# The value bias' products moved behind the set-up's projections, into the queries' banks

## The edit

The key bias now comes second and the value bias third. The key bias' row product stands behind the second query projection, its columns between the third and fourth. The value bias' row product stands in front of the first score block (p0), its columns in front of the product mt, and both write the two PSUM banks of the queries (`ps_o`) in place of the projections' (`ps_a`). The first key and value blocks wait for two biases in place of three.

```diff
 SET_UP = {
-    "PE": "x0 x1 x2 x3 bias0 t0 t1 col0 q0 t2 t3 q1 t4 t5 bias2 q2 q3 col2 bias1 t6 t7 col1 v0 k0 t8 t9 k1 t10 "
-          "t11 v1 t12 t13 v2 t14 t15 k2 k3 u30 u31 p0 u32 p1 u33 p2 m00 p3 m01 p4 m02 p5 m03 p6 m10 p7 m11 p8 m12 p9 "
-          "m13 p10 m20 p11 m21 p12 m22 p13 m23 p14 p15 mt s",
-    "ACT": "x0 x1 x2 x3 fold0 bias0 t0 t1 col0 q0 t2 t3 fold1 fold2 q1 bias2 q2 t4 col2 t5 q3 bias1 t6 t7 col1 v0 "
-           "k0 t8 t9 k1 t10 t11 v1 t12 t13 t14 v2 t15 k2 k3 v3 n0 n1 n2 mt s",
+    "PE": "x0 x1 x2 x3 bias0 t0 t1 col0 q0 t2 t3 q1 bias1 t4 t5 q2 col1 q3 t6 t7 v0 k0 t8 t9 k1 t10 "
+          "t11 v1 t12 t13 v2 t14 t15 k2 k3 u30 u31 bias2 p0 u32 p1 u33 p2 m00 p3 m01 p4 m02 p5 m03 p6 m10 p7 m11 p8 m12 p9 "
+          "m13 p10 m20 p11 m21 p12 m22 p13 m23 p14 p15 col2 mt s",
+    "ACT": "x0 x1 x2 x3 fold0 bias0 t0 t1 col0 q0 t2 t3 fold1 fold2 q1 bias1 t4 t5 q2 col1 q3 t6 t7 v0 "
+           "k0 t8 t9 k1 t10 t11 v1 t12 t13 t14 v2 t15 k2 k3 v3 bias2 n0 n1 n2 col2 mt s",
...
-        BIASES = (0, 2, 1)
+        BIASES = (0, 1, 2)
+
+        def bias_bank(n):
+
+            return (ps_o if n == 2 else ps_a)
...
-                nc.scalar.activation(bias_row[n], ps_a[0][0:1, :], ACT.Copy).then_inc(row_out, 1)
+                nc.scalar.activation(bias_row[n], bias_bank(n)[0][0:1, :], ACT.Copy).then_inc(row_out, 1)
...
-                if n:
+                if n == 1:
                     pe.wait_ge(row_out, n)
+                if n == 2:
+                    pe.wait_ge(q_out, NG)
...
-                            pe.wait_ge(bias_out, 3)
+                            pe.wait_ge(bias_out, 2)
```

More of the change, by code:

```diff
@@ L653, in bias_columns_out @@
                 act.wait_ge(col_mm, n + 1)
-                nc.scalar.activation((qbias, kbias, vbias)[i][:, :], ps_a[1][:, NG * n:NG * (n + 1)], ACT.Copy,
+                nc.scalar.activation((qbias, kbias, vbias)[i][:, :], bias_bank(n)[1][:, NG * n:NG * (n + 1)], ACT.Copy,
                                      scale=A_SCALE if i == 2 else 1.0).then_inc(bias_out, 1)
@@ L783, in bias_in_a_row @@
                 pe.wait_ge(w_in[i], 16)
-                if n:
+                if n == 1:
                     pe.wait_ge(row_out, n)
+                if n == 2:
+                    pe.wait_ge(q_out, NG)
                 for c in range(NC):
-                    last = nc.tensor.matmul(ps_a[0][0:1, :], vectors[:, 2 + min(i, 1), c:c + 1], w_raw[i][:, c, :],
+                    last = nc.tensor.matmul(bias_bank(n)[0][0:1, :], vectors[:, 2 + min(i, 1), c:c + 1], w_raw[i][:, c, :],
                                             start=(c == 0), stop=(c == NC - 1))
@@ L796, in bias_columns @@
                 for g in range(NG):
-                    last = nc.tensor.matmul(ps_a[1][:, NG * n + g:NG * n + g + 1], bias_row[n][:, P * g:P * (g + 1)],
+                    last = nc.tensor.matmul(bias_bank(n)[1][:, NG * n + g:NG * n + g + 1], bias_row[n][:, P * g:P * (g + 1)],
                                             t.ident[0:1, 0:1], start=True, stop=True)
```

## The program it belongs to

```python
xn = _layer_norm(x, g1, b1)
cn = _layer_norm(context, g2, b2)
q = (xn @ Wq.T).reshape(B, Tx, HEADS, HEAD_DIM)
k = (cn @ Wk.T).reshape(B, Tc, HEADS, HEAD_DIM)
v = (cn @ Wv.T).reshape(B, Tc, HEADS, HEAD_DIM)
scores = jnp.einsum('bqhs,bkhs->bhqk', q, k) / np.sqrt(HEAD_DIM)
attn = jax.nn.softmax(scores, axis=-1)
out = jnp.einsum('bhqk,bkhs->bqhs', attn, v).reshape(B, Tx, C)
return out @ Wo.T + bo
```

## Baseline

| what | before |
|---|---|
| median of 3 runs | 962.93 us (961.67 to 963.45) |
| the profiled execution | 962.6 us |
| its span | 960.7 us |
| TensorE matmuls busy | 887.9 us, 92% of the span |
| VectorE busy | 673.4 us, 70% |
| ScalarE busy | 528.8 us, 55% |
| GpSimd busy | 388.8 us, 40% |
| TensorE busy, 28 to 36 us and 36 to 44 us | 7.49 and 8.00 us of 8.00 |
| TensorE busy, 76 to 84 us and 84 to 92 us | 6.64 and 6.01 us of 8.00 |

### Profiler output for the unedited kernel

How to read it: one execution, slowest core, us unless ns; L and a number is a source line. 1 busy time by engine, 2 the same in 40 slices (tenths; PEclk the granted TensorE clock), 3 DMA queues, 4 the chain that set the end, 5 groups by cost and what they waited for, 6 DMA issues and landing times. The chain is left out here.

```text
span 960.7 us, 24410 instructions
## 1 busy us (share of the span) xinstructions
PE 887.9 (92%) x10317; PEld 599.4 (62%) x10317; DVE 673.4 (70%) x1022; ACT 528.8 (55%) x811; POOL 388.8 (40%) x294
## 2 busy tenths in 40 slices
PE   5998999999999999999999999997786579999995
PEld 2464765766765867756767657663444377777772
DVE  7765687656688555678655565665778767999992
ACT  3643354565354564444564544551476448999892
POOL 1130766345566345656444544554330031221112
PEclk9999999999999999999999999998887779999998
DMA  9354121452221342211333202216502828999993
GB/s 340 106 154 116 36 67 38 118 145 68 57 59 43 80 126 73 68 39 43 87 118 94 62 23 52 68 24 249 213 2 88 313 96 325 411 401 400 403 356 44
DMA packets 48453, 134.66 MB, mean 140 GB/s; under 512 B 9893, under 2 KB 11813, under 8 KB 44493
## 3 DMA queue, kind: packets, MB, share of 16 engines
q1 hardware_dynamic: 45354, 126.81, 39.3%
q0 software_dynamic: 2800, 6.04, 3.1%
q10 hardware_dynamic: 192, 0.26, 0.1%
HBM read 95.03 MB, written 11.31 MB: 111 GB/s over the span
## 5 line engine op out<-in xcount | busy, mean ns | idle before, releaser
L465 POOL TENSOR_TENSOR acc_pool<-acc_pool,pT 128x1024 f32<-128x1024 f32 x90 | 211.8, 2354 | 146.1 <-ACT pT L737 144.5
L737 ACT ACTIVATE pT<-ps_s 128x1024 f32<-128x1024 f32 x124 | 126.7, 1022 | 208.8 <-PE ps_s L921 208.8
L571 DVE TENSOR_REDUCE mpart<-ps_b 128x1 f32<-128x512 f32 x256 | 174.6, 687 | 84.0 <-PE ps_b L901 82.4
L885 PE MATMUL ps_a<-wv_hi,cT_hi 128*128 128x128 f16 x1024 | 184.4, 220 | 0.4 <-ACT kbias L654 0.4
L887 PE MATMUL ps_a<-wv_hi,cT_lo 128*128 128x128 f16 x1024 | 183.3, 219 | 0.0
L886 PE MATMUL ps_a<-wv_lo,cT_hi 128*128 128x128 f16 x1024 | 183.2, 219 | 0.0
L566 DVE TENSOR_TENSOR k_lo<-k_f,k_hi 128x512 f16<-128x512 f32 x64 | 72.2, 1129 | 63.5 <-ACT k_hi L710 63.5
L885 PEld LDWEIGHTS ps_a<-wv_hi,cT_hi 128*128 128x128 f16 x1024 | 99.8, 97 | 11.8 <-issue 11.3
L886 PEld LDWEIGHTS ps_a<-wv_lo,cT_hi 128*128 128x128 f16 x1024 | 100.2, 98 | 5.6
L901 PE MATMUL ps_b<-k_stack,q_stack 101*128 101x512 f16 x256 | 96.9, 382 | 3.7 <-DMA k_stack<-k_lo 3.2
L887 PEld LDWEIGHTS ps_a<-wv_hi,cT_lo 128*128 128x128 f16 x1024 | 99.8, 97 | 0.0
(11 more groups left out here) (277 smaller groups left out, 1831.4 us busy)
## 6 DMA issues: line engine op xcount, KB each, us to landing
w_raw<-in_w SPq DMA_DIRECT2D x30, 2048.0 KB, 14.2
raw<-in_context SPq DMA_DIRECT2D x16, 1024.0 KB, 5.9
k_stack<-k_hi SPq DMA_DIRECT2D x252, 64.0 KB, 2.0
k_stack<-k_lo SPq DMA_DIRECT2D x128, 64.0 KB, 2.0
slots_in<-a_zeros SPq DMA_DIRECT2D x1, 3855.0 KB, 12.8
rows_in<-slots_in SPq DMA_DIRECT2D x15, 257.0 KB, 12.3
q_stack<-k_stack SPq DMA_DIRECT2D x12, 128.0 KB, 2.3
x_sb<-in_x SPq DMA_DIRECT2D x2, 512.0 KB, 4.3
```

Source lines behind the costliest of these rows:

```text
L465: nc.gpsimd.tensor_tensor(acc_pool[:, :], pT[:, 0, :] if p == 1 else acc_pool[:, :], pT[:, p % PT, :], ALU.add).then_inc(pool_add, 1)
L571: nc.vector.tensor_reduce(mpart[:, j, kb:kb + 1], bank_at(step)[:, :], AX.X, ALU.max).then_inc(p1_max, 1)
L737: nc.scalar.activation(pT[:, p % PT, :], scores(w, p)[:, :], ACT.Exp, scale=SM_SCALE).then_inc(exp_done, 1)
L885: nc.tensor.matmul(to, cT_hi[:, c, keys], t.wv_hi[:, c, col], start=(c == 0), stop=False)
```

## On the chip

Run time stayed within half a per cent, down by 0.38%.

| | before | after |
|---|---|---|
| median of 22 runs | 962.94 us (955.96 to 966.52) | 958.96 us (952.95 to 962.61) |
| span of the profiled execution | 960.7 us | 955.5 us |
| TensorE matmuls busy | 887.9 us, 92% | 885.5 us, 93% |
| VectorE busy | 673.4 us, 70% | 673.2 us, 70% |
| first value block | 46.28 us | 41.02 us |

The ratio after to before is 0.9962 with a 95% interval of 0.9944 to 0.9979: 3.7 us faster (2.0 to 5.4 us). In the profiled executions the distance between the two grows and shrinks within the set-up and is then constant, 5.04 us at the product for the shifts and 5.00 us at the first matmul of self attention. The difference of the spans, 5.2 us, lies within the interval, as 5.0 us does. Repeated runs of one kernel spread over some 10 us, so the timed ratio cannot resolve single microseconds, and what follows reads places in the traces.

What follows compares the result with a forecast made beforehand. TensorE was taken to pace the set-up: about 4.9 us gained before the first value block, about 3.3 us left at the first score block, plus 0.3 us for the clock: 962.9 - 3.6 = 959.3 us, range 957.0 to 962.0.

Steps and rivals of the forecast that it cites:

- The stretch ahead of the first value block is paced by TensorE, about 4.9 us to gain there: Before the first value block: TensorE works almost back to back; the block moves from 46.28 us to near 41.4 us.
- the 0.35 us wait for the key bias' columns: Ahead of the first value block: this wait goes too, counted in the sum of about 4.9 us.
- the wait for VectorE that the new order fills: Ahead of the first value block: the key bias' product runs where TensorE would wait for DVE; no separate size given.
- The first score block gated by the key store from about 68.9 us, TensorE ready at 69.7 us: First score block, 73.00 us before: store allows it from about 68.9 us, TensorE reaches it at 69.7 us after the product.
- Of the 4.9 us about 3.3 us remain behind the first score block: At the first score block: not all of the 4.9 us arrives; about 3.3 us remain.
- The columns at the end fit into the wait for VectorE's maxima: Before the shifts: the moved columns, 1.05 us, fit into the 1.31 us wait for DVE's maxima.
- 0.3 us for a clock that stays up behind the shifts: Matmuls after the shifts run at half clock; filling the gap could keep the clock up, counted at 0.3 us.
- up to 1.7 us: Behind the shifts: the most a clock kept up could be worth, of which 0.3 us was counted.
- Everything behind shifts alike: Rest of the kernel: TensorE paces it, so the shift reaches the end, 962.9 - 3.6 = 959.3 us.
- The strongest way to the other side: Mask rows' landing moves only about 1.5 us; score blocks start at 71.5 us, end 961.4 us; within 0.2%: chance 0.19.
- half a microsecond: Two context loads ahead of the key store: standing closer, they may cost each other this much.

## Looking back

### Why the prediction was right in its time, and which term of it missed

The prediction was 959.3 us, and 958.96 us was measured. The main cause of the measured gain is the deferral of the value bias' products, 4.64 us of matmuls, from a stretch that TensorE paces to places further on where it waited, 1.84 us for the key store in front of the first score block and 1.31 us for VectorE's maxima; a third wait, 1.36 us in front of the ninth block, was gone as well. With the deferral alone the kernel was 4.1 us faster (1.7 to 6.6 us); with the products put back in front and only the new order kept, no difference was measured (ratio 0.9989, 0.9961 to 1.0017), and the three waits were open again (1.28, 1.31 and 1.19 us).

Places in the steps below are also counted from the end of the second query projection, which lies ahead of the change; executions of the same code reached it up to 1.65 us apart.

- The stretch ahead of the first value block is paced by TensorE, about 4.9 us to gain there. Right: counted from the end of the second query projection the block came 4.90 us earlier, 5.26 us in the span's own time. The prediction's own terms, 4.64 us of products and the 0.35 us wait for the key bias' columns, add to 4.99 us; it named the wait for VectorE that the new order fills and put nothing for it. In the kernel before that wait was 0.51 us:

```profile
29.53 1.08 PE L824 MATMUL ps_b<-ident_sb,raw 128*128 128x128 f32 x8 [0.51 <-DVE raw L502]
```

  It went, and one of 0.39 us for VectorE came in front of the transposes that precede the value block. The order kept by itself gives 0.50 us, but with the deferral it gives 1.25 us, since the key bias' products then lie among waits that would be open otherwise (1.41 us with the deferral alone).
- The first score block gated by the key store from about 68.9 us, TensorE ready at 69.7 us. Right in size: the block started at 69.46 us, straight behind the row product. With three of the product's four chunks left out it still waited 1.62 us for the store. Laid over the changed kernel, whose low keys of the first half were all issued at 67.21 us where they were at 68.40 us in that run, the store would have let the block start at 69.02 us (70.21 - 68.40 + 67.21, an estimate), so the product held it up by about 0.4 us. By the same distance in the kernel before, 1.53 us from 71.47 to 73.00 us, it would be 0.7 us.
- Of the 4.9 us about 3.3 us remain behind the first score block. This is the step that missed. The block itself came 3.54 us earlier, 3.18 us from the projection's end, but what is lost there is given back at the ninth block: before had a second wait, 1.36 us in front of the ninth score block for the second half of the store's low keys, and the changed kernel has none there. From first to ninth block it took 6.99 us in place of 8.50 us. At the product for the shifts it was 5.04 us ahead, 4.68 us counted from the projection's end. The missing term is that wait. It comes from a 1 MB context load issued 4.10 us ahead of the low keys: with that load moved behind the keys in the kernel before, and nothing else changed, the wait was gone and first to ninth block took 6.98 us. In the changed kernel the first score block stands behind the row product, and the low keys are issued 4.84 us behind the load in place of 4.10 us. With three quarters of that product left out the distance was 4.39 us and a wait of 0.38 us was there; why it was not the full 1.36 us is not shown. The Trainium skill, "DMA: Bandwidth & Descriptors", section "Issuing engines are not separate DMA queues", says that DMAs end up on the same 16 DMA engines and interleave with each other. The runs agree: the four low-key transfers took a median of 4.1 us to land with the load 4.10 us ahead of them, and 2.0 us with the load behind them.
- How large the gain at the shifts is, is known less closely than its two decimals. In the run with the load moved, whose code is that of before up to there, the first score block came 0.92 us sooner from the projection's end than in the profile of before. Against that run's first half the change is worth 2.26 us at the first score block, not 3.18 us, and 3.8 us at the shifts (4.68 - 0.92, an estimate).
- The columns at the end fit into the wait for VectorE's maxima. Right: they take 1.05 us and 0.33 us of idle time is left of 1.31 us.
- 0.3 us for a clock that stays up behind the shifts. Nothing came of it: the matmuls there took 0.63 us before and after, and the granted clock was 0.57 from 90 to 94 us before and 0.65 from 86 to 90 us after, so part of either stretch ran at the lower level, 1.2 GHz. The Trainium skill, "TensorE: Matmul & The Clock Gate", section "HAM oscillation — how this bites in real kernels", tells of a kernel that falls to the lower clock at its waits for data. Here the drop stayed with the gap filled. The prediction showed no working for its "up to 1.7 us"; in the kernel with three chunks left out the clock did stay up, and its second exponential followed the first 1.67 us sooner than in the changed kernel.
- Everything behind shifts alike. Right up to self attention, where the first matmul was 5.00 us earlier, as against 5.04 us at the shifts. Behind that the repeated runs spread by some 10 us in either kernel, so whether all of it reaches the end is not resolved: 3.7 us (2.0 to 5.4 us) was timed.
- The strongest way to the other side, a key store that moves by only 1.5 us because the mask rows hang on the first of two context loads, did not happen. That load did move by only 1.51 us, but the store started 4.03 us earlier. The two loads, now closer together, were given half a microsecond: from the issue of the mask rows to the start of the store it took 6.16 us in place of 5.30 us, 0.86 us more. It was 5.40 us in the run with three chunks left out, where the loads are as close, so this cost is not settled.

The forecast of the time was closer than its sum, and that is luck in part: 3.3 us was put where the profiles show some 3.8 to 5.0 us at the shifts, the 0.3 us for the clock did not come, and the timed 3.7 us (2.0 to 5.4 us) fits either figure.

### What to carry to other kernels

A product that is needed late should leave the stretch its engine paces and stand in front of an instruction that waits for something else, here a transfer; its price there is not its length less the wait in front of it, since a delay can also open distance between two transfers that share the DMA engines. List every wait of that engine down to where the stages join again, the second as well as the first, before the sum is closed. And count from a common instruction shortly ahead of the change: executions of the same code differed by up to 1.65 us there, and by 0.92 us again over the next 44 us.

### What the runs showed of the hardware

Four transfers of 64 KB (the low keys of the store's second half) took the longer to land, the closer ahead of them a 1 MB load had been issued. The load took 6.4 to 6.8 us from issue to landing in the five profiles where it stood ahead, so the last 1.4 to 2.7 us of it still ran when the first low keys were issued. One profile of each kernel, in the order of that distance:

| kernel | low keys issued behind the load | median to landing | from their first issue to the ninth score block |
|---|---|---|---|
| before | 4.10 us | 4.1 us | 5.88 us, with a wait |
| only the new order, value bias' products in front | 4.13 us | 4.1 us | 5.71 us, with a wait |
| changed kernel, three of the product's four chunks left out | 4.39 us | 3.4 us | 4.90 us, with a wait |
| changed kernel | 4.84 us | 2.7 us | 4.36 us, no wait |
| only the value bias' products deferred | 5.00 us | 2.5 us | 4.36 us, no wait |
| before, load moved behind the keys | no load ahead | 2.0 us | 4.36 us, no wait |

The 4.36 us are the time of the score blocks in between. A difference of 0.7 us between two issues went with a wait of more than one microsecond. The distance is not all of it: from the load's issue to the ninth block it took 9.98 us in the first kernel of the table and 9.29 us in the third, and what made that difference was not tried.

The clock level behind the shifts was not the same in all kernels. TensorE's windows, 84 to 90 us (busy time of PE, PEld, DVE, ACT and POOL, granted clock, DMA share, GB/s), of the changed kernel first:

```profile
84.00:90.00 6.00, 5.26 (x29) 2.57 (x28) 0.78 (x2) 2.04 (x3) 0.00 (x0) 0.72 0.38 91
```

And of the same kernel with three of the row product's four chunks left out:

```profile
84.00:90.00 6.00, 4.93 (x48) 2.89 (x52) 2.01 (x5) 3.10 (x5) 0.00 (x0) 1.00 0.43 96
```

Both have the same idle times ahead, 0.33 us in front of the shifts' product and 0.74 us in front of the first scores. The first fell to the lower level (1.2 GHz) for about 3 us, the second stayed at 2.4 GHz, and its second exponential started 2.40 us behind the first (86.77 to 89.17 us) where the changed kernel needs 4.07 us (85.50 to 89.57 us). The 1.67 us were kept: counted from the second query projection's end, the kernel whose clock stayed up was 0.38 us ahead at the shifts and 2.05 us ahead at the first matmul of self attention. In the other four kernels the clock fell too, and the two exponentials lay 3.48 to 4.08 us apart. What decides between the levels was not tried; it is one profile of each. A microsecond and more can come and go there whatever the change.
